# First loads of a two-layer graph kernel: x alone and by pairs of batches, the adjacency after it

## The edit

Each pair of batches of x gets a semaphore of its own, and TensorE waits for one pair before it transposes it. SyncE waits for all of x before it issues the loads of H and adj; ScalarE waits for all of x before it issues `adjT`. The masks of tiles 0 and 1 and their row sums, which stood between the copies of the projections, follow them; the masks of tiles 2 and 3 come one place later in VectorE's order, and the row sum of tile 2 stands among the weight norms.

```diff
             for b in range(B):
-                sp.dma_start(x_nat[:, :, b, :], a["x"][b].rearrange("(t p) f -> p t f", p=P)).then_inc(s("x_in"), 16)
+                sp.dma_start(x_nat[:, :, b, :], a["x"][b].rearrange("(t p) f -> p t f", p=P)).then_inc(s(f"x_in{b // 2}"), 16)
+            for bp in range(BP):
+                sp.wait_ge(s(f"x_in{bp}"), 32)
             for half in range(2):
                 sp.dma_start(mask_t[half * E:half * E + E, :], a["HT"]).then_inc(s("ht_in"), 16)
...
                 act.dma_start(b_out[half * F:half * F + F, :], a["b_out"]).then_inc(s("wo_in"), 16)
+            for bp in range(BP):
+                act.wait_ge(s(f"x_in{bp}"), 32)
             for t in range(T):
                 act.dma_start(adjT[:, t, :], a["adjT"][t * P:t * P + P, :]).then_inc(s("adjT_in"), 16)
...
             for i in range(1, T * BP, 2):
-                if i in (1, 5):
-                    degree(i // 4)
                 act.wait_ge(s("proj_made"), i + 1)
                 act.activation(proj[:, i // BP, i % BP, :], ps[:, i % 4, 0:WCOL], ACT.Copy).then_inc(s("proj_out1"), 1)
 
+            degree(0)
+            degree(1)
             act.wait_ge(s("wh_in"), 32)
             for h in range(HEADS):
+                if h == 4:
+                    degree(2)
...
-            for t in range(2, T):
+            for t in range(3, T):
                 degree(t)
...
-            pe.wait_ge(s("x_in"), 16 * B)
             pe.wait_ge(s("ones_made"), 1)
             for q in range(2 * BP):
+                if q % 2 == 0:
+                    pe.wait_ge(s(f"x_in{q // 2}"), 32)
                 if q >= 4:
                     pe.wait_ge(s(f"xt_out{q % 2}"), (q - 4) // 2 + 1)
...
             for i in range(0, T * BP, 2):
-                if i in (0, 4):
-                    mask_adj(i // 4)
                 dve.wait_ge(s("proj_made"), i + 1)
                 v.tensor_copy(proj[:, i // BP, i % BP, :], ps[:, i % 4, 0:WCOL]).then_inc(s("proj_out0"), 1)
 
+            mask_adj(0)
             dve.wait_ge(s("ht_in"), 48)
             v.tensor_scalar(mask_t[:], mask_t[:], 0.0, None, ALU.is_gt).then_inc(s("mask_t_made"), 1)
             dve.wait_ge(s("mask_t_made"), 1)
             link(v.tensor_scalar(edge_bias[:], mask_t[:], -MASKED, MASKED, ALU.mult, ALU.add))
-            mask_adj(2)
+            mask_adj(1)
...
-            mask_adj(3)
+            mask_adj(2)
             dve.wait_ge(s("rank_made"), 1)
...
+            mask_adj(3)
             mask_adj(4)
```

## The program it belongs to

```python
h = x @ W
maskEN = H.T
s = jax.nn.leaky_relu(h @ a_node, 0.2)
logits = jnp.where(maskEN[None, :, :] > 0, s[:, None, :], NEG)
alpha = jax.nn.softmax(logits, axis=-1)
agg = jnp.einsum('ben,bnf->bef', alpha, h)
...
deg = jnp.maximum(adj.sum(-1), 1.0)[:, None]
industry = jnp.einsum('nm,bmf->bnf', adj / deg, x @ W_ind)
...
x = _layernorm(x + _L0_gnn_ref(x, ...), axis=-1)
x = _layernorm(x + _L1_gnn_ref(x, adj, ...), axis=-1)
```

## Where the time went without the edit

| | before |
|---|---|
| median of 3 runs | 2208.67 us |
| lowest, highest | 2205.35, 2208.78 us |
| the profiled execution: its time, its span | 2210.83, 2208.9 us |
| its mean granted TensorE clock | 0.961 |
| TensorE busy | 1939.6 us (88%) |
| VectorE busy | 1516.3 us (69%) |
| ScalarE busy | 1551.6 us (70%) |
| GpSimd busy | 1377.8 us (62%) |

### One profiled run, no edit

One profiled execution on the slowest core, in us unless ns is written; L12 is line 12 of the kernel. 1 busy time (PEld: TensorE's weight loads), 2 busy tenths in 40 slices (PEclk: granted clock), 3 DMA queues, 4 the chain that ended last, 5 costly groups with the idle time before them and its releaser, 6 DMA issues.

```text
span 2208.9 us, 38559 instructions
## 1 busy us (share of the span) xinstructions
PE 1939.6 (88%) x9575; PEld 966.1 (44%) x9582; DVE 1516.3 (69%) x2686; ACT 1551.6 (70%) x2406; POOL 1377.8 (62%) x817
## 2 busy tenths in 40 slices
PE   4977766389999999999999999999999999999994
PEld 3442222144544444454454444445445445444442
DVE  2538997666766775776677677667667766765676
ACT  2204444278887886888788788778878877887883
POOL 0025998247665765766667576666756766675663
PEclk9989998599999999999999999999999999999997
DMA  7100000045444543544444454544544554454543
GB/s 191 38 0 0 0 0 1 10 77 103 87 86 82 100 81 72 107 82 91 84 91 90 76 100 83 100 84 76 104 76 86 95 95 77 82 100 70 92 86 67
DMA packets 635425, 166.91 MB, mean 76 GB/s; under 512 B 631920, under 2 KB 633200, under 8 KB 635376
## 3 DMA queue, kind: packets, MB, share of 16 engines
q1 hardware_dynamic: 628672, 160.90, 39.0%
q10 hardware_dynamic: 6704, 5.40, 0.9%
HBM read 13.13 MB, written 2.10 MB: 7 GB/s over the span
## 4 chain that ended last, share of the span: by engine, by line
PE 71%; DVE 9%; issue 8%; POOL 4%; ACT 2%; SPq 2%; DMA 1%; DVEq 1%; POOLq 0%; ACTq 0%
PE ps L826 17%; PE ps L839 12%; PE ps L855 11%; PE ps L859 11%; PE ps L873 6%; PE ps L866 3%; PE ps L891 3%; PE ps L639 2%; POOL adjT L1552 2%; PE ps L880 2%; POOL tmp_d L1548 2%; DVE onorm L1388 2%; DVE pt L1377 2%; PE ps L881 1%; ACT probs L447 1%
## 5 line engine op out<-in xcount | busy, mean ns | idle before, releaser
L1365 DVE CUSTOM_DVE_ANT_0 masked<-ps,adj_mask,cur_scale 128x1024 f32<-128x1024 f32 x576 | 739.0, 1283 | 462.6 <-PE ps L826 323.4
L1597 POOL TENSOR_TENSOR d_lo<-probs,d_hi 128x1024 f16<-128x1024 f32 x288 | 614.6, 2134 | 228.7 <-ACT d_hi L456 208.5
L1589 POOL TENSOR_SCALAR zm<-zc 128x512 f32<-128x512 f32 x144 | 276.3, 1919 | 356.4 <-issue 292.3
L839 PE MATMUL ps<-ident,probs 128*128 128x128 f32 x2304 | 307.2, 277 | 50.8 <-DVE ax L1401 25.8
L826 PE MATMUL ps<-ax,y_hi 128*128 (+1 forms) x1152 | 346.0, 382 | 1.7 <-ACT ax L545 1.1
L826 PE MATMUL ps<-ax,y_lo 128*128 (+1 forms) x1152 | 345.8, 382 | 0.0
L447 ACT ACTIVATE probs<-masked,neg_max 128x1024 f32<-128x1024 f32 x288 | 330.2, 1147 | 4.6
L447 ACT ACTIVATE probs<-masked,shift 128x1024 f32<-128x1024 f32 x288 | 327.3, 1136 | 0.9 <-DVE shift L1369 0.5
L839 PEld LDWEIGHTS ps<-ident,probs 128*128 128x128 f32 x2304 | 267.7, 143 | 130.1 <-DVE pt L1377 52.9
L456 ACT ACTIVATE d_hi<-probs 128x1024 f16<-128x1024 f32 x288 | 304.2, 1056 | 19.9
L464 ACT ACTIVATE pt<-ps 128x512 f32<-128x512 f32 x288 | 171.7, 596 | 171.2 <-PE ps L839 167.2
(11 more groups left out here) (253 smaller groups left out, 2416.8 us busy)
## 6 DMA issues: line engine op xcount, KB each, us to landing
pt_hi<-d_hi SPq DMA_TRANSPOSE x288, 3.2
pt_lo<-d_lo SPq DMA_TRANSPOSE x288, 3.3
adjT<-in_adjT ACTq DMA_DIRECT2D x8, 512.0 KB, 12.1
tmp_d<-in_adj SPq DMA_DIRECT2D x8, 512.0 KB, 3.3
x_nat<-in_x SPq DMA_DIRECT2D x8, 256.0 KB, 7.5
out<-x SPq DMA_DIRECT2D x4, 512.0 KB, 4.5
w_all<-in_WhT ACTq DMA_DIRECT2D x2, 256.0 KB, 6.3
w_out<-in_W_out ACTq DMA_DIRECT2D x2, 256.0 KB, 7.4
```

The lines of the kernel that those rows point to most:

```text
L839: last = nc.tensor.transpose(ps[:, 4 + m // 4, m % 4 * P:m % 4 * P + P], probs[:, t % 4, m * P:m * P + P], ident[:])
L1365: nc.vector.tensor_tensor_reduce(out=masked[:, t % 2, :], in0=ps[:, 2 * (t % 2):2 * (t % 2) + 2, :].rearrange("p a b -> p (a b)"), in1=adj ...
L1589: g.tensor_scalar(zm[:, cc, :], zc[:, cc, :], 0.0, -0.99, ALU.min, ALU.mult).then_inc(s("zm"), 1)
L1597: g.tensor_tensor(d_lo[:, t, :], probs[:, t, :], d_hi[:, t, :], ALU.subtract).then_inc(s("d_lo"), 1)
```

## A guess before measuring

One serial chain in the first 75 us, from x landing through TensorE's transposes, projections and sums, was taken to set the end. 7 us won minus 2 given back made 5 us net: 2204 us, range 2199 to 2209.

## Timing with the edit

About level: a run takes 0.25% less time than it did.

The changed kernel takes 2203.32 us (median of 8 runs, 2200.94 to 2207.05) against 2209.09 us of the kernel before in the same comparison: ratio 0.9975, 95% interval [0.9967, 0.9984], 5.8 us less. The profiled execution of the changed kernel is the slowest of its eight (2207.05 us, span 2205.1 us), so its whole span says less than its first 75 us.

A forecast was written before the change was run, and what follows sets the result against it.

The forecast's parts named there:

- the hold on the first adjacency tile: Projections, TensorE stopped 29.2 to 35.7 us: no copy waits for adj afterwards, projections end near 44, about 7 us won.
- ScalarE's wait for x: Before the first x_t copy: adjT issues (4.2 us) and table load (1.3 us) delay transposes 5 and 7; projections start near 28.
- five projections would run at the lower clock: Projections at mixed clock: five at 0.86 us and 27 at 0.43 us, ending near 44 us.
- about 2 us are given back: After the projections: later tile loads, late last row sum and first edge exponential with table load delay TensorE some 2 us.
- the late last row sum: Tiles 2 to 7 stream later: last row sum ends about 21 us after the projections instead of 18.7.
- the strongest way to no gain: Clock falls between early transposes, stays low for half the projections, ending at 47: 2208.5 us; chance of within 0.2% 0.43.
- the 4 us given back: In the no-gain case, the late adjacency tiles give back 4 us after projections ending at 47.

## Review

### Why the prediction was right

The main cause of the 5.8 us is that the 32 projections no longer wait, after the fourth, for the first adjacency tile (the hold): they take 14.2 us instead of 24.0 us. Of these 9.8 us, 6.6 us were TensorE standing idle and 3.2 us were the lower clock after it: the same 64 passes kept TensorE busy for 17.38 us before, at a mean granted clock of 0.79, and for 14.16 us after, at 1.00 (length, busy PE PEld DVE ACT POOL, granted clock, DMA share, GB/s; before, then after):

```profile
27.20:51.20 24.00, 17.38 (x64) 14.05 (x64) 7.96 (x19) 7.76 (x20) 0.00 (x0) 0.79 0.50 189
```

```profile
29.40:43.70 14.30, 14.16 (x64) 12.08 (x64) 6.86 (x17) 5.80 (x16) 0.00 (x0) 1.00 0.63 233
```

Of the 9.8 us, 2.3 us are lost because the projections start later (29.49 against 27.21 us), and 2.1 us in the steps behind them; 5.4 us are left where the first transposes of the edge softmax (the edge transposes below) start. With only the masks and row sums moved behind the projections, and every load as before, the kernel took 2202.26 us, ratio 0.9963 [0.9947, 0.9980]; with only the loads and the waits for x changed it took 2210.75 us, ratio 1.0005 [0.9991, 1.0018]; the kernel before took 2210.22 us beside them.

Point by point, what the prediction said and what came:

- That the hold on the first adjacency tile, and the clock lost in it, carry the gain: right. It said 7 us won by the end of the projections and 5 us net, 2204 us; the trace shows 7.5 us and 5.4 us where the edge transposes start, and the time was 2203.32 us. That the hold costs the clock too was tested by itself: with the hold left in and TensorE given extra matmuls during it, the clock stayed at 1.00 from 35.7 to 42 us, and the kernel took 2205.33 us, ratio 0.9977 [0.9966, 0.9988], with the projections ending 2.5 us earlier than before.
- That ScalarE's wait for x, its eight adjT issues and its table load would delay the last transposes, so that loading x alone gains nothing: right in kind, small in size. The projections were forecast to start near 28 us, which the prediction called hardly earlier than before; they started at 27.21 before, so 28 was later already, and they came at 29.49. x was forecast in at 18.5 and came at about 19.7. That is the price of the load part: with the old loads and the new order they started at 27.31.
- That five projections would run at the lower clock: wrong. All 32 ran at full rate; it was the transposes ahead of them that ran slowly (421 ns or more each, against 272 ns later). By luck this error (14.2 us for a forecast of 15.9) and the late start (1.5 us) nearly cancelled, and the projections ended at 43.65 us for a forecast near 44.
- That about 2 us are given back: right in sum by luck, wrong in its parts. The forecast put it down to the late last row sum and the exponential behind it. The last row sum did end 21 us after the projections, as forecast, but TensorE waited only 0.38 us for the exponential. The other 1.7 us: 0.6 us because the first adjacency mask (0.68 us on VectorE) now stands ahead of the mask of H that the counts wait for, and most of the rest because the matmuls behind it ran at the lower clock for longer (granted clock 0.64 from 46 to 48 us and 0.50 from 48 to 57 us; in the kernel before 0.54 from 55 to 66.2 us): the counts took 2.11 us against 1.93, the rank matmuls 3.67 against 3.37, the edge scores 3.63 against 3.15.
- That the strongest way to no gain was a clock that stays low for half of the projections, which then end at 47 us: it did not come, since the projections ran at 1.00. Its sum does not hold either: from 28 us, 16 projections at 0.86 us and 16 at 0.43 us end at 48.6 us, and with the 4 us given back this rival was a loss of 1.4 us and not an equal time.

The Trainium skill, page "TensorE: Matmul & The Clock Gate", section "HAM oscillation — how this bites in real kernels", tells the same of a matmul kernel: a wait for a transfer between bursts of matmuls sends the clock back, and the next burst starts slow. The trace agrees; these are the stretches of the kernel before around its hold (length, busy PE PEld DVE ACT POOL, granted clock, DMA share, GB/s):

```profile
29.20:31.00 1.80, 0.00 (x0) 0.00 (x0) 0.00 (x0) 0.00 (x0) 0.00 (x0) 1.00 1.02 401
31.00:32.50 1.50, 0.00 (x0) 0.00 (x0) 0.00 (x0) 0.00 (x0) 0.00 (x0) 0.68 1.02 407
32.50:34.00 1.50, 0.00 (x0) 0.00 (x0) 0.00 (x0) 0.00 (x0) 0.00 (x0) 0.50 1.04 415
...
40.00:41.00 1.00, 1.00 (x3) 0.80 (x3) 0.43 (x1) 0.00 (x0) 0.00 (x0) 0.50 0.63 250
41.00:42.00 1.00, 1.00 (x4) 0.79 (x3) 0.00 (x0) 0.39 (x1) 0.00 (x0) 0.62 0.00 0
42.00:43.00 1.00, 1.00 (x7) 0.86 (x6) 0.50 (x2) 0.39 (x1) 0.00 (x0) 1.00 0.00 0
```

TensorE is idle from 29.2 us, the clock falls in that idle time to 0.50 of full speed, which is 1.2 GHz, and after the hold only 3 matmul passes touch a microsecond, until it is granted 1.00 (2.4 GHz) again near 42 us and 7 do.

What stays open: whether the load part costs the whole kernel anything. It costs 2.1 us at the edge transposes (67.68 us against 65.62 us with the order alone), but only 0.5 us of that is left at 183 us, and the totals, 2203.32 and 2202.26 us, are not told apart: the intervals of their ratios overlap. Why the lead shrinks on the way was not followed. A version in which ScalarE copies x_t before it issues adjT was not tried.

### What to carry to other kernels

When two engines drain a matmul's banks in program order, anything put between their copies that waits for a late transfer stops the matmuls too; move it behind the last copy, even if the work itself then runs later. Price such a stop twice, by its length and by the slower clock behind it: here 6.6 us and 3.2 us, with more slow matmuls further on. The second price varies with when the clock falls: with the loads alone changed the stop was 7.1 us, and the same passes lost 2.5 us (16.64 us busy against 14.16). Where such a stop can't be moved, matmuls whose results nobody reads can win back the second price: put into the hold of the kernel before, they took it to 2205.33 us, ratio 0.9977 [0.9966, 0.9988]. And before a load is made to wait for another on an engine's own queue, look at what that engine computes next: here the 5.5 us of issues and table load behind the wait held back the copies that the early transposes needed.

### What the hardware showed that was not expected

The granted clock in the records reads 1.00 from the first microsecond, but the first transposes did not run at that rate. The same 128x128 transposes (median of each group in ns, by line; the x transposes of the kernel before, then of the changed one, and the edge transposes of the changed one):

```profile
L604 PE MATMUL ps<-ident,x_nat x32: 272/416/476, 21.0 to 26.2; 128*128 128x128 f32 x32
```

```profile
L611 PE MATMUL ps<-ident,x_nat x32: 421/421/477, 7.4 to 28.3; 128*128 128x128 f32 x32
...
L664 PE MATMUL ps<-ident,tmp_b x32: 272/272/333, 67.7 to 124.0; 128*128 128x128 f32 x32
```

The three numbers are the shortest, median and longest of one. In the kernel before, transposes in one row got to 272 ns by their end (426 ns on average from 20.9 to 23 us, 272 ns from 25 to 26 us, while the loads ran on); in the changed kernel, cut up by the waits for x and ScalarE, not one of the 32 did. What such a transpose takes at a recorded clock of 0.50 stands later in the kernel before, in a stretch without loads:

```profile
L805 PE MATMUL ps<-ident,tmp_b x4: 421/421/476, 397.4 to 398.1; 128*128 128x128 f32 x4
```

```profile
397.40:398.50 1.10, 1.10 (x4) 0.71 (x4) 0.00 (x0) 0.00 (x0) 0.00 (x0) 0.50 0.00 0
```

These are the durations of the early ones. So early transposes by pairs ran at the rate of 0.50, and the record's 1.00 says nothing of the clock before its first change. The Trainium skill, page "TensorE: Matmul & The Clock Gate", section "What's actually happening", gives the half rate as the default state, which activity lifts; the durations agree with that, the recorded clock does not.

The second surprise is how far the clock of one stretch reaches: keeping TensorE busy through the hold won 2.5 us by the end of the projections, and 4.2 us by the edge transposes, because the rank matmuls then took 1.93 us instead of 3.37 us and the edge scores 2.93 us instead of 3.15 us.
